# Attention stage one step deeper, with the first normalisation's rows on GpSimd instead of VectorE

### What is the reference?

```python
mod = (_silu(c) @ wmod).reshape(16, 6, 1, -1)
sa, ca, ga, sb, cb, gb = (mod[:, k] for k in range(6))
ga = (2 * (ga >= 0) - 1) * jnp.maximum(jnp.abs(ga), 0.25)      # gb likewise
h = _layernorm(x) * (1 + ca) + sa
x = x + ga * attention(h, Wk, Wq, Wv)                          # causal softmax
h = _layernorm(x) * (1 + cb) + sb
x = x + gb * moe(h)                                            # routed experts + shared expert
```

### What does the change do?

The rows of the first normalisation (`normalised_rows`) move from VectorE to GpSimd. The statistics of the first normalisation are made two blocks ahead instead of one, and `first_rows`, `modulated_rows` and `key_side` one block ahead of the iteration instead of in it. On each of the four engines the functions of one iteration stand in a new order. `mean_variance(0, c)` waits until the rows of the block before are made, and the exponentials wait on `rsum_done` instead of `x2_done`.

```diff
--- before.py
+++ after.py
@@ -411,6 +411,16 @@
                     pool.wait_ge(rstd_done[1], c + 1)
                     nc.gpsimd.tensor_tensor(shift[:], neg_mean[:], rstd[1][:], ALU.mult).then_inc(shift_done, 1)
 
+            def normalised_rows(c):
+
+                pool.wait_ge(x_in[c], 16)
+                pool.wait_ge(rstd_done[0], c + 1)
+                wait(pool, xnT_done[0], c)
+                for t in range(TPC):
+                    ins = nc.gpsimd.tensor_scalar(xn[0][:, t, :], x_all[:, TPC * c + t, :], mv[0][:, t, 0:1],
+                                                  rstd[0][:, t:t + 1], ALU.subtract, ALU.mult)
+                ins.then_inc(xn_done[0], 1)
+
             def split_rows(c):
 
                 pool.wait_ge(h2T_done, c + 1)
@@ -445,18 +455,19 @@
                                         ALU.mult).then_inc(comb_done, 1)
 
             deviation(0, 0)
-            for i in range(NC_ + 2):
-                if i + 1 < NC_:
-                    deviation(0, i + 1)
-                if i >= 4:
-                    combine(i - 4)
-                if 1 <= i <= NC_:
-                    deviation(1, i - 1)
-                if i < NC_:
+            normalised_rows(0)
+            for i in range(-1, NC_ + 2):
+                if 0 <= i < NC_:
                     gate_values(i)
                 if i >= 2:
                     split_rows(i - 2)
-            combine(NC_ - 2)
+                if i >= 3:
+                    combine(i - 3)
+                if 1 <= i <= NC_:
+                    deviation(1, i - 1)
+                if i + 2 < NC_:
+                    deviation(0, i + 2)
+                    normalised_rows(i + 2)
             for c in range(NC_):
                 shared_hidden(c)
 
@@ -530,7 +541,7 @@
                 for q in range(BPC):
                     act_e.wait_ge(max_done, BPC * c + q + 1)
                     wait(act_e, pT_mm, BPC * (c - 1) + q + 1)
-                    wait(act_e, x2_done, c)
+                    wait(act_e, rsum_done, c)
                     for r, w in enumerate((slice(0, P), slice(P, SW))):
                         ins = nc.scalar.activation(probs[:, q, w], attn_ps[q][:, w], ACT.Exp,
                                                    bias=neg_max[:, 2 * q + r:2 * q + r + 1],
@@ -610,23 +621,25 @@
 
             act_e.wait_ge(qk_mm, 1)
             nc.scalar.activation(wqk[:], bank[3][:, 0:D], ACT.Copy, scale=float(D) ** -0.5).then_inc(wqk_ready, 1)
+            modulated_rows(0)
+            key_side(0)
             for i in range(NC_ + 2):
-                if i < NC_:
-                    modulated_rows(i)
+                if i >= 2:
+                    normalised(i - 2)
                 if 1 <= i <= NC_:
                     probabilities(i - 1)
                     values(i - 1)
                     transposed_probabilities(i - 1)
-                if i < NC_:
-                    key_side(i)
-                if i >= 2:
-                    normalised(i - 2)
                 if i >= 2:
                     expert_rows(i - 2)
+                if i + 1 < NC_:
+                    modulated_rows(i + 1)
                 if i >= 2:
                     router_tanh(i - 2)
                 if i >= 4:
                     comb_rows(i - 4)
+                if i + 1 < NC_:
+                    key_side(i + 1)
             for c in range(NC_):
                 if c in COMB_BEFORE:
                     comb_rows(COMB_BEFORE[c])
@@ -796,24 +809,28 @@
                                               ident[:])
                 ins.then_inc(yT_mm, 1)
 
+            first_rows(0)
+            key_side(0)
+            scores(0)
             for i in range(NC_ + 2):
-                if i < NC_:
-                    first_rows(i)
-                if 1 <= i <= NC_:
-                    values(i - 1)
-                if i < NC_:
-                    key_side(i)
                 if 1 <= i <= NC_:
                     transposed_probabilities(i - 1)
-                    attention_out(i - 1)
                 if i >= 2:
                     second_rows(i - 2)
-                if i < NC_:
+                if i + 1 < NC_:
+                    first_rows(i + 1)
+                if 1 <= i < NC_:
                     scores(i)
+                if 1 <= i <= NC_:
+                    attention_out(i - 1)
                 if i >= 2:
                     router(i - 2)
                 if i >= 4:
                     comb_rows(i - 4)
+                if i < NC_:
+                    values(i)
+                if i + 1 < NC_:
+                    key_side(i + 1)
 
 
 
@@ -889,6 +906,8 @@
 
             def mean_variance(k, c):
                 dve.wait_ge(stats_done[k], c + 1)
+                if k == 0:
+                    wait(dve, xn_done[0], c)
                 for t in range(TPC):
                     ins = v.bn_aggr(mv[k][:, t, :], stats[k][:, t, :])
                 ins.then_inc(mean_done[k], 1)
@@ -900,15 +919,6 @@
                 if k == 1:
                     v.tensor_scalar(neg_mean[:], mv[1][:, :, 0], -1.0, None, ALU.mult)
                 v.tensor_scalar(veps[k][:], mv[k][:, :, 1], EPS, None, ALU.add).then_inc(var_done[k], 1)
-
-            def normalised_rows(c):
-
-                dve.wait_ge(rstd_done[0], c + 1)
-                wait(dve, xnT_done[0], c)
-                for t in range(TPC):
-                    ins = v.tensor_scalar(xn[0][:, t, :], x_all[:, TPC * c + t, :], mv[0][:, t, 0:1],
-                                          rstd[0][:, t:t + 1], ALU.subtract, ALU.mult)
-                ins.then_inc(xn_done[0], 1)
 
             def maxima(c, q):
 
@@ -988,7 +998,6 @@
             sum_stats(0, 0)
             mean_variance(0, 0)
             variance_eps(0, 0)
-            normalised_rows(0)
             dve.wait_ge(mod_mm, 2)
             link(v.tensor_copy(modT[:].rearrange("p k b -> p (k b)"), bank[1][:, 0:NMOD * BATCH]))
             dve.sem_inc(mod_copied, 1)
@@ -1053,64 +1062,48 @@
                 v.tensor_tensor(y[c % 2][:].rearrange("p t d -> p (t d)"), t_ps[c % 2][:],
                                 x_all[:, tiles(c), :].rearrange("p t d -> p (t d)"), ALU.add).then_inc(y_done, 1)
 
-            for i in range(NC_ + 3):
-
-
-                a, b, r, d = i + 1, i - 1, i - 3, i - 4
-                has_a, has_b, has_r, has_d = (0 <= k < NC_ for k in (a, b, r, d))
-                if has_b:
-                    maxima(b, 0)
-                if has_d:
-                    route(d, 5)
-                if has_b:
-                    maxima(b, 1)
-                if has_d:
-                    route(d, 6)
-                if has_a:
-                    sum_stats(0, a)
-                if has_d:
-                    route(d, 7)
-                if has_a:
-                    mean_variance(0, a)
-                if has_d:
-                    route(d, 8)
-                if has_a:
-                    variance_eps(0, a)
-                if has_d:
-                    route(d, 9)
+            for i in range(-1, NC_ + 2):
+                m, a, b, r, d = i, i + 2, i - 1, i - 2, i - 3
+                has_m, has_a, has_b, has_r, has_d = (0 <= k < NC_ for k in (m, a, b, r, d))
                 if has_b:
                     sum_inverses(b)
                 if has_d:
+                    route(d, 5)
+                    route(d, 6)
+                if has_m:
+                    maxima(m, 0)
+                if has_d:
+                    route(d, 7)
+                if has_m:
+                    maxima(m, 1)
+                if has_d:
+                    route(d, 8)
+                    route(d, 9)
                     route(d, 10)
                 if i == 0:
                     dve.wait_ge(weights_in, 16 * 3)
                     v.tensor_scalar(bias_half[:], bias_sb[:], 0.5, None, ALU.add).then_inc(bias_ready, 1)
                 if i == 1:
-
                     v.memset(acc[:, FP32_STEPS * CT:], 0.0)
                     dve.wait_ge(shared_in, 16 * 4)
                     split_pair(wd_shared, 0, 0)
-                if has_r:
-                    route(r, 0)
-                if has_a:
-                    normalised_rows(a)
-                if has_r:
-                    route(r, 1)
                 if has_b:
                     residual(b)
-                if has_r:
-                    route(r, 2)
+                if has_a:
+                    sum_stats(0, a)
                 if has_b:
                     sum_stats(1, b)
-                if has_r:
-                    route(r, 3)
+                if has_a:
+                    mean_variance(0, a)
                 if has_b:
                     mean_variance(1, b)
+                if has_a:
+                    variance_eps(0, a)
+                if has_b:
                     variance_eps(1, b)
                 if has_r:
-                    route(r, 4)
-
-
+                    for k in range(5):
+                        route(r, k)
 
             c = NC_ - 1
             dve.wait_ge(combT_done, c)
```

### What did one profiled run look like?

The page is one execution under the profiler, slowest core; times in us unless marked ns, Lnnn a source line. Parts: engine busy times, 40 slices in busy tenths (PEclk is TensorE's granted clock), DMA queues, the critical chain, the costliest instruction groups (busy, mean ns, idle before and its releaser), DMA issues.

```text
span 370.6 us, 6223 instructions
## 1 busy us (share of the span) xinstructions
PE 332.7 (90%) x1598; PEld 255.3 (69%) x1598; DVE 311.7 (84%) x871; ACT 215.4 (58%) x452; POOL 223.1 (60%) x226
## 2 busy tenths in 40 slices
PE   3767888788749999999999999999999999999992
PEld 3546766667637657777777777777777777777661
DVE  3656579998888479999999999999999999999664
ACT  1244567876666766565656566565656566565451
POOL 3123235665446466776868686877768686877450
PEclk9968999999996999999999999999999999999999
DMA  6620000000001179565749393847658393936024
GB/s 167 171 97 2 0 1 3 14 18 15 17 14 31 35 172 215 111 141 108 157 93 203 58 215 85 180 108 140 145 104 179 69 225 64 203 88 142 0 86 142
DMA packets 24453, 37.24 MB, mean 100 GB/s; under 512 B 9952, under 2 KB 20336, under 8 KB 20976
## 3 DMA queue, kind: packets, MB, share of 16 engines
q1 hardware_dynamic: 24432, 37.00, 45.2%
HBM read 33.82 MB, written 3.17 MB: 100 GB/s over the span
## 4 chain that ended last, share of the span: by engine, by line
POOL 36%; issue 23%; PE 17%; ACT 11%; DVE 5%; SPq 3%; DMA 3%; POOLq 1%; ACTq 0%; DVEq 0%
POOL weighted L470 28%; ACT xn L508 3%; POOL wd_lo L480 2%; ACT probs L535 2%; POOL gu_lo L478 2%; DVE hidden L1029 2%; ACT hid_hi L586 2%; PE bank L739 2%; PE bank L781 2%; SPq L288 2%; POOL gu_lo L476 1%; PE bank L668 1%; DMA ga_all<-ga_dram 1%; PE bank L761 1%; PE bank L748 1%
## 5 line engine op out<-in xcount | busy, mean ns | idle before, releaser
L470 POOL TENSOR_TENSOR weighted<-silu,comb_b 128x512 f32<-128x512 f32 x104 | 135.4, 1302 | 58.8 <-ACT silu L571 58.7
L571 ACT ACTIVATE silu<-bank 128x512 f32<-128x512 f32 x112 | 67.1, 599 | 46.3 <-PE bank L763 45.9
L761 PE MATMUL bank<-h_hi,gu_lo 128*128 128x512 f32 x224 | 93.6, 418 | 0.3 <-issue 0.3
L1034 DVE TENSOR_TENSOR hid_lo<-hidden,hid_hi 128x512 fp32r<-128x512 f32 x98 | 81.4, 831 | 11.1 <-ACT hid_hi L586 3.2
L762 PE MATMUL bank<-h_lo,gu_hi 128*128 128x512 f32 x224 | 88.9, 397 | 0.0
L763 PE MATMUL bank<-h_hi,gu_hi 128*128 128x512 f32 x224 | 88.9, 397 | 0.0
L586 ACT CAST hid_hi<-hidden 128x512 fp32r<-128x512 f32 x98 | 61.0, 623 | 46.1 <-DVE hidden L1029 45.7
L1029 DVE TENSOR_TENSOR hidden<-bank,weighted 128x512 f32<-128x512 f32 x104 | 70.6, 679 | 6.9 <-POOL weighted L470 6.7
L1041 DVE TENSOR_TENSOR acc<-bank,acc 128x512 f32<-128x512 f32 x106 | 71.5, 676 | 0.1
L761 PEld LDWEIGHTS bank<-h_hi,gu_lo 128*128 128x128 f32 x224 | 42.2, 189 | 24.2 <-DVE hidden L1029 12.7
L763 PEld LDWEIGHTS bank<-h_hi,gu_hi 128*128 128x128 f32 x224 | 42.4, 189 | 10.3
(11 more groups left out here) (165 smaller groups left out, 491.6 us busy)
## 6 DMA issues: line engine op xcount, KB each, us to landing
comb_b<-comb_dram SPq DMA_DIRECT2D x52, 512.0 KB, 6.8
x_all<-x SPq DMA_DIRECT2D x8, 256.0 KB, 5.5
out<-y SPq DMA_DIRECT2D x8, 256.0 KB, 2.3
gu_raw<-w_gu SPq DMA_DIRECT2D x28, 64.0 KB, 4.0
ga_all<-ga_dram SPq DMA_DIRECT2D x1, 1024.0 KB, 4.7
comb_dram<-combT SPq DMA_DIRECT2D x8, 128.0 KB, 2.3
wd_raw<-w_down SPq DMA_DIRECT2D x26, 32.0 KB, 3.1
wmod_sb<-wmod SPq DMA_DIRECT2D x1, 384.0 KB, 4.1
```

What stands on the lines that cost most here:

```text
L470: nc.gpsimd.tensor_tensor(weighted[c % 2][:], silu[c % 2][:], comb_b[u][:, chunk_cols(c)], ALU.mult).then_inc(weighted_done, 1)
L571: nc.scalar.activation(silu[c % 2][:], gate_ps[c % 2][:], ACT.Silu).then_inc(silu_done, 1)
L761: nc.tensor.matmul(dst[:], gu_lo[u][:, half, :], hi, start=True, stop=False)
L1034: v.tensor_tensor(hid_lo[c % 2][:], hidden[c % 2][:], hid_hi[c % 2][:], ALU.subtract).then_inc(low_done, 1)
```

### What were the times without the change?

| | before |
|---|---|
| time, median of 3 runs | 368.28 us (367.57 to 369.85) |
| the profiled execution: its own time | 372.87 us |
| the profiled execution: its span in the trace | 370.6 us |
| PE busy | 332.7 us (90%) |
| DVE busy | 311.7 us (84%) |
| ACT busy | 215.4 us (58%) |
| POOL busy | 223.1 us (60%) |
| mean granted TensorE clock | 0.976 |

### Faster or slower?

New time over old: 1.093, so slower.

The changed kernel takes 404.69 us (median of 4 runs, 403.18 to 405.35), the kernel before 369.06 us beside it (4 runs). The ratio is 1.093, with a 95% interval of 1.087 to 1.098: slower by about 35 us. The profiled execution of the changed kernel took 405.35 us, with a span of 403.6 us against 370.6.

What follows compares the result with a forecast made beforehand. The prediction took VectorE to bound the old attention stage and a new ring of about 14.2 us a block, against 10.8, to bound the changed one. Seven steps adding about 21 us, plus a start some 3 us later, made 392 us, range 380 to 404.

Steps and rivals of the forecast that it cites:

- a ring closes: Attention stage: second normalisation of block c-1, now before the exponentials of c, ties attention_out(c-1) to attention_out(c), once around per block.
- this ring is the whole cause: Attention stage: the way through ScalarE's second normalisation was the only tie named, adding about 21 us over seven steps.
- The length of the ring: Attention stage, residual of one block to the next: terms sum to about 14.2 us a block against 10.8.
- residual to the start of the power: Attention block: 2.8 us, with about 1.3 more for the statistics of block c+2 that VectorE works between.
- eight transposes of rows: TensorE in an attention block, before the scores: about 1.0 us.
- ten score products: TensorE in an attention block: 0.22 us each, 2.2 us together.
- the lower clock: TensorE, attention stage: idle over 4 us in each step, after which a lower clock could add some more; no size given.
- The end terms: Seven steps add about 21 us, first attention_out some 3 us later, tail gains half a microsecond, expert stage only starts later.
- VectorE bounds the stage before: Attention stage of the kernel before: VectorE, busy 10.24 of 10.8 us a block, sets the time; TensorE, 9.15, comes next.
- the slack that the prediction gave the normalisation in the old order: ScalarE, kernel before: the second normalisation stands behind the exponentials, with slack; no size given.
- a faster kernel would take 357 us: Attention stage: the ring has unseen slack, TensorE's 9.15 us become the block's time, 1.6 us saved on seven blocks.

### Why was the prediction right in kind and short by 13 us?

**The cause.** The main cause of the slowdown, from 369.06 to 404.69 us, is the new order of the lists on ScalarE and TensorE: each block of the attention stage has to wait for a chain through the block before it. It is not the move of the first normalisation's rows to GpSimd. The old order with only that move took 368.46 us, beside 370.72 for the kernel before on the same chip; the changed kernel with only the rows put back on VectorE took 407.19 us; the changed kernel with three places of its order undone, and the rows still on GpSimd, took 370.97 us, beside 370.27; and with the second normalisation alone put back before the exponentials, it took 415.33 us. The residuals of successive blocks, 10.5 us apart before, are 14.7 us apart on average in the changed kernel.

**That a ring closes**, a chain of waits from a step of one block back to the same step of the next: right. The prediction had it close because ScalarE makes the second normalisation of block c-1 before the exponentials of block c. In the trace the ring runs from the residual at 94.85 us to the next at 110.75 us without a gap. With all three places undone the kernel took 370.97 us, and with this one alone put back 415.33, so the place costs 44 us by itself. In that last kernel GpSimd's list held the power back as well: the way from the residual to the power took 4.9 us, against 3.6 in the changed kernel.

**That this ring is the whole cause**: incomplete. The prediction named one tie; the order holds three. With ScalarE's normalisation alone put behind the exponentials, the time stayed at 405.24 us, as TensorE still made the transposes of rows before the scores; with those moved too it was 388.85 us, as the exponentials still stood behind ScalarE's copy of TensorE's last product; with that copy moved it was 370.97 us. The first tie costs 44 us alone and the third 18 us; the second was not run alone. Chains in parallel hide one another, so undoing one shows little.

**The length of the ring**, 14.2 us a block: short. The first five steps from residual to residual took 15.4 us on average (14.8 to 15.9). In a block of 15.9 us the terms stand so:

| term | predicted, us | measured, us |
|---|---|---|
| residual to the start of the power | 4.1 | 3.57 |
| power, product, hand-overs | 1.4 | 1.45 |
| normalised rows | 1.7 | 1.65 |
| exponentials and transposed probabilities | 2.5 | 2.55 |
| eight transposes of rows | 1.0 | 1.71 |
| ten score products | 2.2 | 3.52 |
| six output products and the hand-over | 1.3 | 1.45 |
| sum | 14.2 | 15.90 |

The step that failed in size is that the transposes of rows and the score products were priced at the full clock, a score product at 0.22 us; the lower clock was named in a sentence but had no number in the sum. In the changed kernel TensorE stands idle for 4.6 us in this block, waiting for the exponentials, and when it resumes a product takes 0.43 us: 1.3 us more for the scores and 0.7 for the transposes. The way from the residual to the power was priced 0.5 us too long, which hid part of the miss. The Trainium skill, TensorE: Matmul & The Clock Gate, section "What's actually happening", gives two states for the clock, 1.2 and 2.4 GHz. The trace agrees: the mean clock of 0.79 is a mix of products of 0.43 and 0.22 us, with one of 0.29 at the switch.

**The end terms.** The seven steps from the first residual to the last were to add 21 us and added 29.2. The first output products of the stage were to come 3 us later, and their residual came 3.85 us later. What follows the last residual was to gain half a microsecond and gained none. The expert stage was to start later only, and did: its busy times are unchanged. These are the 33.0 us between the two traces. The medians differ by 35.6, as the profiled execution of the kernel before, at 372.87 us, was 3.8 us above its median. So the predicted 392 us became 404.69, just above the upper bound of 404.

**That VectorE bounds the stage before**: wrong. It was read off VectorE's 10.24 busy us in a block of 10.8. With 1.9 us taken from VectorE in the old order, the block still took 10.74 us, and the kernel gained 0.6% (interval 0.1 to 1.0%). What sets the block before is itself a chain: the second normalisation on ScalarE, TensorE's scores and router products, then ScalarE's exponentials and copies, up to the next normalisation, 10.75 us after the first in the chain of waits of the kernel before:

```profile
71.03 1.56 ACT xn L508 x4
...
81.17 0.61 ACT gT L522
81.78 1.56 ACT xn L508 x4
```

So the slack that the prediction gave the normalisation in the old order is only towards the power that it needs: in this block it began at 81.65 us, 4.6 us after GpSimd's part was ready at 77.01. It lies on the chain that sets the pace. The forecast that a faster kernel would take 357 us rested on VectorE being the bound and TensorE the next one, so it would have been too hopeful even without the new order. The Trainium skill, Perfetto Trace Analysis, section "Identifying the Most-Contended Engine", takes the engine of highest occupancy as the one to optimise first. Here the measurement decides otherwise: VectorE had 95% in the stage, and relieving it was worth almost nothing.

### What carries over to other kernels?

In a software pipeline of engines with fixed lists, check a new order by walking around: start at one step of block c-1, follow in-order lists and semaphores, and see whether the same step of block c is reached; if so, the sum of that way is the pace, however idle the engines are, and of several ways the longest sets it. Look for all of them before undoing one: here three ties lay side by side, and the first one undone gave nothing back. And when a new wait leaves TensorE idle, price the work behind it at the clock that the trace shows after such a gap, not at the full one.

### What did the runs show of the hardware?

TensorE's clock can fall after the idle time is over, while the engine is already busy again. The kernel with two of the three places undone, the normalisation on ScalarE and the transposes of rows on TensorE, took 388.85 us. One gap in it reads as follows. Columns: window, length, then busy time and instructions of PE, PEld, DVE, ACT and POOL, granted clock, DMA share, GB/s.

```profile
76.10:79.30 3.20, 1.09 (x6) 0.62 (x7) 2.29 (x19) 3.18 (x12) 2.96 (x5) 1.00 0.18 41
79.30:80.00 0.70, 0.67 (x6) 0.70 (x6) 0.21 (x2) 0.70 (x3) 0.70 (x2) 0.94 0.00 0
80.00:83.40 3.40, 3.40 (x19) 3.40 (x18) 1.41 (x10) 1.10 (x3) 2.57 (x4) 0.51 0.02 5
83.40:84.70 1.30, 1.30 (x14) 1.30 (x13) 1.06 (x5) 0.00 (x0) 0.00 (x0) 1.00 0.00 0
```

TensorE is busy for only 1.09 us of the first 3.2, at clock 1.00; the clock falls to half 0.7 us after the scores have begun, and it comes back 3.4 us later. At half the clock those 3.4 us of products cost about 1.7 us, an estimate from the stretch's length. The fall does not always come so late: in the changed kernel the clock was already down to 0.53 between 101.5 and 102.0 us, while TensorE stood idle until 102.37, and it was back at 1.00 from 108.5 us.

A tile of the first normalisation's rows (128x128, one tensor and two scalars per partition) took 814 ns on GpSimd on average in the old order and 825 in the changed kernel, against 419 ns on VectorE in the kernel before. Between 60 and 100 us of each trace it is 793 and 852 ns against 547. The Trainium skill, GPSIMD Engine Reference, section "Engine selection", calls operations with one input roughly line-rate on GpSimd and has those with two about twice as slow as on VectorE. This one has one tensor as input and was slower all the same, 1.9 to 2.0 times over all tiles and 1.4 to 1.6 times in the middle of the stage, so here the measurement decides. In the changed kernel this cost no time: with the rows alone put back on VectorE it took 407.19 us.
